# Eight unread products of 512 columns among the small products of tokens and gates by slot

## The chip, the cores and the metric

The program runs on all 8 cores of one Trainium2 chip. Each core works on 4 of the 32 sequences and none waits for another. The time is in microseconds on the device, that of the slowest core. All 8 cores load the same program, so an edit changes all of them.

## The reference, cut to what matters

A residual stream of 32 x 256 tokens of width 128 passes six sublayers. Two of them, the first and the third, are the same expert-choice layer: each of 8 experts picks 65 of the 256 tokens of a sequence by score, runs them through a small network, and adds the gated result back.

```
scores = softmax(x @ router_w.T)                     # b, s, e
gate_vals, sel_idx = top_k(swapaxes(scores), 65)     # b, e, 65
tokens = x[b_idx, sel_idx]
h = gelu(tokens @ w1[e] + b1[e]); y = h @ w2[e] + b2[e]
out = zeros_like(x).at[b_idx, sel_idx].add(y * gate_vals)
x = x + 0.5 * out
```

Between and behind them stand two attention layers (the second with a small dense network) and two layers in which each token chooses two experts.

## The kernel before, in words

Everything stays on chip between the sublayers, and each sublayer is a block with one hand-written program for each engine; semaphores order the engines against each other. The function `expert_choice` builds the expert-choice layer and is called twice, with the tags a (the first sublayer) and c (the third).

Within a layer the token choice ends on VectorE, which writes `at`, a matrix of ones and zeros (token by slot) for every sequence, chunk of 128 tokens and expert (line 1369), and `tg`, which holds for every token its number and its gate in two parts (lines 1507 to 1511). TensorE multiplies the tokens by `at` to gather them (line 1636), and ScalarE and VectorE store the result as `chosen_hi` and `chosen_lo` (lines 1387, 1389). Behind that TensorE follows a loop of 11 steps over the 8 experts, in this order in each step: `up(step)`, 12 products of 260 columns (lines 259 to 261, 4 chunks times three parts); in step 0 alone `turn_slots`; `turn(step-2)`, four transposes; `down(step-1)`, 12 products of 260 columns (lines 259 to 261 again); `scatter(step-3)`, eight products of 256 columns with 65 rows (line 1683). So the order around the slots is up(0), turn_slots, up(1), down(0), up(2), turn(0), down(1) and so on. Each function begins with its waits.

`turn_slots` (line 1687) is where the edit is. It turns the tokens' numbers and gates from "by token" to "by slot": for each of 4 sequences and 8 experts it makes two products, which load 65 columns of `at` as weights and stream 4 columns of `tg`, 64 in all. Its one wait is for `tg`, and its last product increments `s_slot`. VectorE waits for that in `store_slots` (line 1513), in step 0 of its own loop behind `rest_of_h(0)`, and copies the result to `tg_sum` (lines 1516 to 1519). From there on VectorE has, in program order, the rest of a late weight (line 253, layer a only), its half of the spread matrices (line 1378) and the bias of y (line 1526). GpSimd waits for the same copies to make its half of the spread matrices, which the scatter needs. Layer a also splits the weights of all 8 experts into two parts; layer c uses them again.

`ps_o` is the bank pair in which the scatter sums up. During the gather it holds gathered tokens of odd sequences; up(0) stands behind the wait for all of them to be stored. The scatter's first product in a bank is marked as the start of a sum.

Elsewhere the kernel has products whose result nobody reads, from the helper `keep_warm` (line 113), which streams 512 columns of `sel`. In expert_choice it is called in layer c only, ahead of the gather (8 and 10 products).

Of the kernel before, what the change touches and what calls it, by code (L numbers as in the profile page):

```python
# [19 lines left out]
P = 128  # L20
# [1280 lines left out]
def expert_choice(nc, tag, T, W, ahead, pool_first=None, loads=(), late_loads=(), start=None):  # L1301
# [19 lines left out]
    with ExitStack() as ctx:  # L1321
# [21 lines left out]
        ps_o = n.ps("ps_o", [P, 2, 512])  # L1343
# [224 lines left out]
        def _(pe):  # L1568
# [118 lines left out]
            def turn_slots():  # L1687
                pe.wait_ge(s_tg, 2)
                for b in range(BATCH):
                    for e in range(E):  # L1690
                        for c in range(CH):
                            ins = pe.matmul(by_slot[:, b, e, :], at[:, b, c, e, :], tg[:, c * BATCH + b, e, :], start=c == 0, stop=c == CH - 1)
                ins.then_inc(s_slot, 1)

            for step in range(E + 3):
                if step < E:
                    up(step)
                if step == 0:
                    turn_slots()
                if 2 <= step <= E + 1:  # L1700
                    turn(step - 2)
                if 1 <= step <= E:
                    down(step - 1)
                if step >= 3:
                    scatter(step - 3)
# [216 lines left out]
```

## Time and profile before

| | us |
|---|---|
| median of 3 runs | 634.36 (633.9 to 634.38) |
| the profiled execution's own time | 634.0 |
| its span (core 7, the slowest; cores 626.0 to 632.1) | 632.1 |
| TensorE products busy | 555.3 (88%) |
| TensorE weight loads busy | 459.1 (73%) |
| VectorE busy | 461.7 (73%) |
| ScalarE busy | 371.7 (59%) |
| GpSimd busy | 155.7 (25%) |

The profile shows one execution on its slowest core; other cores can be asked for. Times are counted from the first instruction of the core. A product's duration runs until its result has landed, so products overlap, and what a stream of them takes is read from the steps between their starts.
### The profile page before, as it was taken

The page shows a single profiled execution, that of the slowest core. Times are in us where ns is not written, and L with a number is a line of the kernel's source. Part 1 is how long each engine was busy: PE and PEld are TensorE (multiplying, and loading weights), DVE is VectorE, ACT ScalarE, POOL GpSimd, SP SyncE. Part 2 cuts the span into 40 slices and gives each one's busy share as a digit, 9 for nine tenths or more (in the row PEclk, how much of TensorE's full clock was granted, in tenths as well). Part 3 has the DMA queues.
Part 4 walks back from the last instruction along what each step waited for, and adds up shares of the span by engine and source line. Part 5 has one row for each costly group of instructions (what it writes and reads, how often), then busy time and mean ns, then how long its engine had stood idle before and what let it go on. Part 6 is the DMA issues. An engine that isn't in the chain of part 4 may idle for free. (4 is left out here: it accounts for less than half of the span.)

```text
span 632.1 us, 10024 instructions; the slowest of 8 cores (626.0 to 632.1 us)
## 1 busy us (share of the span) xinstructions
PE 555.3 (88%) x3544; PEld 459.1 (73%) x3544; DVE 461.7 (73%) x1122; ACT 371.7 (59%) x560; POOL 155.7 (25%) x146
## 2 busy tenths in 40 slices
PE   4399987999857998889999987999997959999996
PEld 3298866777636998667888856888876847888884
DVE  3859857777547386869999967676873476988885
ACT  2269525777622575577787834666654318777774
POOL 4686854010042344100000865101000120000000
PEclk9989969999976799798999999999999979999999
DMA  7421201111000000145633000100100001111111
GB/s 181 123 67 39 63 2 33 26 27 36 1 0 1 1 2 2 33 103 137 130 84 111 20 0 17 35 18 22 31 2 1 1 1 52 52 59 41 33 35 34
DMA packets 27943, 26.18 MB, mean 41 GB/s; under 512 B 4095, under 2 KB 21139, under 8 KB 27894
## 3 DMA queue, kind: packets, MB, share of 16 engines
q1 hardware_dynamic: 27894, 25.54, 15.1%
q8 instruction: 29, 0.48, 0.3%
q14 instruction: 20, 0.16, 0.1%
HBM read 21.27 MB, written 0.59 MB: 35 GB/s over the span
## 5 line engine op out<-in xcount | busy, mean ns | idle before, releaser
L668 DVE CUSTOM_DVE_ANT_0 ec_sums<-ec_ps_s,k_within 128x256 f32<-128x256 f32 x128 | 48.3, 421 | 20.9 <-PE ec_ps_s L849 20.4
L1035 ACT ACTIVATE ec_pT<-ec_ps_t 128x512 f32<-128x512 f32 x64 | 38.2, 599 | 31.3 <-PE ec_ps_t L871 30.3
L662 DVE TENSOR_REDUCE b_mx<-b_ps_s 128x2 f32<-128x512 f32 x64 | 43.2, 687 | 18.1 <-PE b_ps_s L849 18.0
L1035 ACT ACTIVATE b_pT<-b_ps_t 128x512 f32<-128x512 f32 x64 | 37.9, 598 | 20.7 <-PE b_ps_t L862 20.0
L432 ACT ACTIVATE f_h<-f_ps_h 128x1024 f32<-128x1024 f32 x36 | 36.8, 1028 | 17.9 <-PE f_ps_h L261 17.9
L432 ACT ACTIVATE d_h<-d_ps_h 128x1024 f32<-128x1024 f32 x36 | 36.6, 1027 | 15.4 <-PE d_ps_h L261 15.4
L442 ACT ACTIVATE d_hh<-d_h 128x1024 fp32r<-128x1024 f32 x36 | 37.2, 1057 | 7.1 <-DVE d_h L487 7.0
L442 ACT ACTIVATE f_hh<-f_h 128x1024 fp32r<-128x1024 f32 x36 | 38.0, 1062 | 5.0 <-DVE f_h L487 4.8
L862 PE MATMUL b_ps_t<-b_qm,b_kz 128*128 128x256 f32 x128 | 36.0, 317 | 3.5 <-DVE b_qm L676 2.2
L496 DVE TENSOR_TENSOR f_hl<-f_h,f_hh 128x1024 fp32r<-128x1024 f32 x32 | 38.8, 1222 | 0.1
L496 DVE TENSOR_TENSOR d_hl<-d_h,d_hh 128x1024 fp32r<-128x1024 f32 x32 | 37.9, 1221 | 0.3
L862 PE MATMUL ec_ps_t<-ec_qm,ec_kz 128*128 128x256 f32 x128 | 36.4, 315 | 1.3 <-DVE ec_qm L676 0.9
L849 PE MATMUL b_ps_s<-b_kz,b_qs 128*128 128x256 f32 x128 | 32.3, 286 | 3.0 <-DMA b_kz<-b_ks 2.0
L849 PE MATMUL ec_ps_s<-ec_kz,ec_qs 128*128 128x256 f32 x128 | 32.4, 286 | 2.6 <-DMA ec_kz<-ec_ks 1.5
L862 PEld LDWEIGHTS b_ps_t<-b_qm,b_kz 128*128 128x128 f32 x128 | 23.1, 188 | 13.0 <-ACT b_pT L1035 6.6
L259 PE MATMUL d_ps_y<-d_hh,k_stack_hi 128*128 128x512 f32 x72 | 29.1, 404 | 3.6 <-DVE d_hl L496 3.6
L1378 POOL TENSOR_SCALAR a_spread<-k_time,a_tg_sum 65x256 fp32r<-65x256 f32 x16 | 29.8, 1876 | 6.5 <-PE a_ps_o L1683 5.1
L862 PEld LDWEIGHTS ec_ps_t<-ec_qm,ec_kz 128*128 128x128 f32 x128 | 23.4, 189 | 8.8 <-ACT ec_pT L1035 5.6
L259 PE MATMUL d_ps_h<-d_xh,k_stack_hi 128*128 128x512 f32 x72 | 29.0, 402 | 0.6 <-ACT d_h L432 0.6
L259 PE MATMUL f_ps_h<-f_xh,k_stack_hi 128*128 128x512 f32 x72 | 28.7, 399 | 0.6 <-ACT f_h L432 0.6
L259 PE MATMUL f_ps_y<-f_hh,k_stack_hi 128*128 128x512 f32 x72 | 28.6, 397 | 0.7 <-DVE f_hl L496 0.7
L261 PE MATMUL d_ps_y<-d_hl,k_stack_hi 128*128 128x512 f32 x72 | 28.9, 401 | 0.0
(545 smaller groups left out, 1726.8 us busy)
## 6 DMA issues: line engine op xcount, KB each, us to landing
k_rawstack<-in_L_ffn_w SPq DMA_DIRECT2D x12, 256.0 KB, 3.5
k_rawstack<-in_L_ffn_routed_up SPq DMA_DIRECT2D x8, 256.0 KB, 2.8
k_rawstack<-in_L_ffn_routed_down SPq DMA_DIRECT2D x8, 256.0 KB, 3.2
d_gates_wide<-gate_rows SPq DMA_DIRECT2D x8, 256.0 KB, 5.2
d_xT<-gate_rows SPq DMA_DIRECT2D x8, 256.0 KB, 3.7
f_gates_wide<-gate_rows SPq DMA_DIRECT2D x8, 256.0 KB, 3.5
f_xT<-gate_rows SPq DMA_DIRECT2D x8, 256.0 KB, 3.4
b_kz<-b_ks SPq DMA_DIRECT2D x28, 64.0 KB, 2.0
```

The costliest lines, as they stand in the source:

```text
L259: pe.matmul(out, wa[cols], ma, start=first, stop=False)
L261: return pe.matmul(out, wa[cols], mb, start=False, stop=last)
L432: act.activation(h[m % 2][:, HALVES[half], :], ps_h[:, HALVES[half], :], ACT.Gelu).then_inc(s_gelu[half], 1)
L442: act.activation(hh[m % 2][:, HALVES[half], :], h[m % 2][:, HALVES[half], :], ACT.Copy, scale=0.5 if m < SHARED else 1.0).then_inc(s_hi[ha ...
L496: dve.tensor_tensor(dst, src, rounded.bitcast(F32), ALU.subtract).then_inc(s_lo[half], 1)
L662: ins = dve.tensor_reduce(mx[:, u, :], ps_s[:, head % 2, :, :], AX.X, ALU.max)
L668: ins = dve.tensor_tensor_reduce(sums[:, head % 2, c, :], ps_s[:, head % 2, c, :], dist["within"][:, c, :], 1.0, LOWEST, ALU.add, ALU.max, ...
L849: ins = pe.matmul(ps_s[:, head % 2, c, :], qs[n % 2][:, g, c * P:(c + 1) * P], kz[n % 3][:, g, h, :], start=True, stop=True)
L862: ins = pe.matmul(ps_t[:, head % 2, c, :], kz[n % 3][:, g, h, c * P:(c + 1) * P], qm[n % 2][:, g, :], start=c == 0 or dist is None, stop=d ...
L1035: act.activation(pT[:, head % (QUADS * HG), :, :], ps_t[:, head % 2, :, :], ACT.Exp, scale=SM_SCALE).then_inc(sem["probs"], 1)
L1378: ins = eng.tensor_scalar(spread[:, e % RING, b, :], T["time"][:, :], tg_sum[:, 0, k:k + 1], None, ALU.is_equal)
```

## The change

In `turn_slots`, behind the products of the third and of the sixth expert of each sequence, TensorE streams 512 columns of the first expert's rounded weights against 128 of them, into the first bank of `ps_o`. That makes eight such products in a layer, sixteen in the program. Nobody reads them, they wait for nothing and increment nothing; the last small product still carries the increment.

```diff
                     for e in range(E):
                         for c in range(CH):
                             ins = pe.matmul(by_slot[:, b, e, :], at[:, b, c, e, :], tg[:, c * BATCH + b, e, :], start=c == 0, stop=c == CH - 1)
+                        if e in (2, 5):
+
+                            wh = W["buffers"]["wh"][0]
+                            pe.matmul(ps_o[:, 0, :], wh[:, 0, 0:P], wh[:, 0, 0:512], start=True, stop=True)
                 ins.then_inc(s_slot, 1)
```

## Rows read from the trace of the kernel before

**Rows 1.** Span and mean granted clock of two of the cores.
```profile
core 1: 626.0 us, clock 0.956
...
core 7: 632.1 us, clock 0.954
```

**Rows 2.** TensorE in order of time, core 7, layer a: start us, us, what.
```profile
37.51 4.16 PE L1692 MATMUL a_ps_yt<-a_tg,a_at 128*65 128x4 f32 x64
41.52 0.57 PE L259 MATMUL a_ps_h<-a_chosen_hi,w_wh 128*128 128x260 f32 x1
41.89 0.42 PE L260 MATMUL a_ps_h<-a_chosen_hi,w_wl 128*128 128x260 f32 x1
...
44.05 0.42 PE L261 MATMUL a_ps_h<-a_chosen_lo,w_wh 128*128 128x260 f32 x1
...
45.75 0.29 PE L259 MATMUL a_ps_h<-a_chosen_hi,w_wh 128*128 128x260 f32 x1
```

**Rows 3.** The same, core 7, layer c.
```profile
209.22 5.06 PE L1692 MATMUL c_ps_yt<-c_tg,c_at 128*65 128x4 f32 x64
214.15 0.57 PE L259 MATMUL c_ps_h<-c_chosen_hi,w_wh 128*128 128x260 f32 x1
...
219.03 0.29 PE L259 MATMUL c_ps_h<-c_chosen_hi,w_wh 128*128 128x260 f32 x1
```

**Rows 4.** Core 7 by stretch: length, busy us of each engine, granted clock, DMA.
```profile
40.00:42.00 2.00, 2.00 (x26) 2.00 (x26) 1.37 (x3) 0.76 (x1) 0.67 (x4) 0.74 0.00 0
...
44.00:46.00 2.00, 2.00 (x18) 2.00 (x17) 0.52 (x3) 1.46 (x4) 2.00 (x3) 0.91 0.50 168
...
210.00:212.00 2.00, 2.00 (x34) 2.00 (x34) 0.45 (x1) 1.43 (x2) 0.00 (x0) 0.90 0.00 0
...
218.00:220.00 2.00, 2.00 (x17) 2.00 (x17) 0.77 (x2) 1.08 (x1) 2.00 (x3) 0.89 0.00 0
```

**Rows 5.** TensorE in order of time, core 1, layer a.
```profile
36.76 3.89 PE L1692 MATMUL a_ps_yt<-a_tg,a_at 128*65 128x4 f32 x64
40.52 0.37 PE L259 MATMUL a_ps_h<-a_chosen_hi,w_wh 128*128 128x260 f32 x1
40.72 0.28 PE L260 MATMUL a_ps_h<-a_chosen_hi,w_wl 128*128 128x260 f32 x1
...
42.03 0.28 PE L259 MATMUL a_ps_yt<-a_hh,w_wh 128*128 128x260 f32 x1
...
43.47 0.28 PE L259 MATMUL a_ps_h<-a_chosen_hi,w_wh 128*128 128x260 f32 x1
```

**Rows 6.** VectorE in order of time, core 7: its first read of the slots.
```profile
41.70 0.19 DVE L1516 COPY a_tg_sum<-a_ps_yt 65x32 f32<-65x32 f32 x1 [0.62 <-PE a_ps_yt L1692]
...
214.32 0.18 DVE L1516 COPY c_tg_sum<-c_ps_yt 65x32 f32<-65x32 f32 x1 [1.52 <-PE c_ps_yt L1692]
```

**Rows 7.** TensorE in order of time, core 7, products of 512 columns in later layers.
```profile
285.20 0.50 PE L259 MATMUL d_ps_y<-d_hh,k_stack_hi 128*128 128x512 f32 x1 [2.88 <-DVE d_hl L496]
...
286.69 0.60 PE L259 MATMUL d_ps_y<-d_hh,k_stack_hi 128*128 128x512 f32 x1
...
290.08 0.43 PE L261 MATMUL d_ps_h<-d_xl,k_stack_hi 128*128 128x512 f32 x1
...
522.76 0.39 PE L260 MATMUL f_ps_h<-f_xh,k_stack_lo 128*128 128x512 f32 x1
...
524.86 0.39 PE L260 MATMUL f_ps_h<-f_xh,k_stack_lo 128*128 128x512 f32 x1
```

**Rows 8.** Slots of layer c on core 1; layer a on core 6, then its layer c.
```profile
L1692 PE MATMUL c_ps_yt<-c_tg,c_at x64: 170/198/252, 206.9 to 211.6; 128*65 128x4 f32 x64
...
36.95 4.29 PE L1692 MATMUL a_ps_yt<-a_tg,a_at 128*65 128x4 f32 x64
...
46.45 0.42 PE L259 MATMUL a_ps_h<-a_chosen_hi,w_wh 128*128 128x260 f32 x1
...
L1692 PE MATMUL c_ps_yt<-c_tg,c_at x64: 170/198/252, 208.2 to 212.7; 128*65 128x4 f32 x64
```

## The prediction

> **What bounds the kernel now.** I read the cores first. Core 7 is one of the two slowest, with a span of 632.1 us, and core 1 is among the fastest with 626.0 [rows 1]. The sum is made on core 7, against the profiled execution's own 634.0 us: its span and 1.9 us around it. The median of the runs shown, 634.36, lies 0.36 above that, so the forecast carries as much doubt from that alone. A measurement of this kernel can tell about 0.2%, 1.27 us, from no change.
>
> Then I read the stretch around the small products on TensorE (line 1692), once in each expert-choice layer, with the granted clock. In layer a they start at 37.51 and end at 41.52; in layer c they take 209.22 to 214.15 [rows 2, 3]. The reader should see two things. First, TensorE has no gap there: it is busy 2.00 of every 2.00 us. Second, the granted clock falls in the middle of it all the same, from 2.4 to 1.2 GHz. Taking 1.00 before and 0.50 behind, the 0.74 of 40 to 42 puts the fall at 40.96, 3.45 us after the small products began; the 0.90 of 210 to 212 puts it at 211.6, 2.4 us after; the rises are at 44.36 and 218.44 by the same reckoning [rows 4]. What the engine did before each fall was load 65 columns and stream 4, again and again.
>
> What this costs is read from the same work at the high level. On core 1 the clock did not fall in layer a, and from the first small product, over the slots and 24 products of 260 columns (up(1) and down(0)), to the first product of up(2) it took 43.47 - 36.76 = 6.71 us [rows 5]. Core 7 took 45.75 - 37.51 = 8.24 in layer a and 219.03 - 209.22 = 9.81 in layer c [rows 2, 3]. So the fall costs core 7 1.53 and 3.10 us, and 4.63 is all that there is to win.
>
> The chain runs through here: VectorE's first read of the small products' result waited 0.62 and 1.52 us for TensorE [rows 6], and both spread operations, on VectorE and on GpSimd, wait for that read.
>
> **Prices.** At the high level a small product takes 3.76 / 64 = 0.0588 us and one of 260 columns (42.03 - 40.72) / 11 = 0.119 [rows 5]. At the low level, 64 less the 41 that fit into 2.4 us leaves 23 in 2.55, 0.111 each; a product of 260 columns takes (44.05 - 41.89) / 10 = 0.216 [rows 2 to 4]. A filler of 512 columns is priced by the same form elsewhere: (524.86 - 522.76) / 9 = 0.233 at the high level, (290.08 - 286.69) / 8 = 0.424 at the low one [rows 7]. Its weight load might lie bare: the first large product after the slots took 0.20 to the next instead of 0.119, 0.08 more [rows 5], at most 0.65 a layer. I take nothing, because the load of the small product behind a filler then lies under the filler; the 0.65 stays in the range. A gain from the filler itself is excluded: TensorE issues in order and there was no gap to fill.
>
> By the Trainium skill's page "TensorE: Matmul & The Clock Gate" (section "Wait — 56ns, not 53.3ns?") 512 columns take 2.5 ns over 512/2.4, about 216 ns; eight would cost 1.73 us. The rows' 0.233 is 8% above that, and the sum keeps 0.233.
>
> **The change part by part.** Each layer gets eight products: 8 x 0.233 = 1.87 us on TensorE at the high level, all of it on the path, since nothing covers a full engine. They carry no wait and no increment. The bank that they write was emptied before (up(0) stands behind those waits) and the first scatter product clears it again, so no new wait arises and no queue of SP or GpSimd is touched. What is late next is VectorE's read of the slots, with the weight split, the spreads and the bias add queued behind it, GpSimd's spreads and TensorE's own up(1).
>
> *Clock held throughout*: 64 x 0.0588 + 1.87 = 5.63 for the slots, 0.08 and 24 x 0.119 = 2.86 to up(2): 8.57 us. Against 8.24 that is +0.33 in layer a, against 9.81 it is -1.24 in layer c. So even then the sum on core 7 is -0.9 us.
>
> *Layer a, forecast*: I expect the fall still to come, since between the fillers the engine does what it did before each fall, and fillers make up only a third of the slots' time (2 x 0.233 of 1.41 per batch). A row shows that large products near by don't exclude a fall: at 285.20 TensorE came out of a pause of 2.88 us, streamed six products of 512 columns without a gap, and at 286.69 the next one already took the low level's 0.40 [rows 7]. If the fall comes 3.45 us after the start, as now, 38 small products and 5 fillers are done; 26 x 0.111 + 3 x 0.424 = 4.16 are left, and the slots end at 7.61 instead of 4.01. The clock rose 2.84 us after the large products began in layer a and 4.29 after in layer c [rows 2 to 4]. With 2.84, 13 products run low and 11 high (1.30): up(2) at 11.75, +3.5 us. The ends are +0.33 (held) and, with no rise before up(2), 7.61 + 24 x 0.216 = 12.8, +4.6; I take +3.5, as it goes by the same layer's rise.
>
> How much of it arrives? Core 7 is 1.53 later at up(2) than core 1, and its next slots come 209.22 - 37.51 = 171.7 after these, against 170.1 on core 1: 1.6, the whole. Core 6 is 9.50 - 6.71 = 2.79 later and its next slots come 171.2 after, 1.1: four tenths [rows 2, 3, 5, 8]. I take 0.8, nearer to the core that sets the end: **+2.8 us**.
>
> *Layer c, forecast*: there the fall now comes 2.4 us after the start. In these 2.4 us there will be three fillers, behind nine to twelve large products, so I expect this fall to be passed over and the next to come about where the slots end, at 5.63, after a stretch that held nothing but slots and fillers. Then up(2) comes at 5.63 + 2.84 + 1.30 = 9.77 or, with the rise after 4.29, at 5.63 + 4.29 + 0.49 = 10.41: 10.1, **+0.3 us**. The ends are -1.24 (held) and a fall at 2.4 as now: 36 x 0.111 + 5 x 0.424 = 6.12 left, slots to 8.5, up(2) between 12.7 and 13.3, +3.2.
>
> **Sum**: 634.0 + 2.8 + 0.3 = **637.1 us**, slower.
>
> **The rivals.**
> *Held in both layers* (the other side). Place: the slots; price: 8.57 to up(2) in each. It decides if the granted clock stays at 1.00 from the first filler to up(2) in both layers: 0.33 x 0.8 - 1.24 = -1.0, 633.0 us. For it: fillers are the kind of work under which the clock rose at 44.36 and 218.44. Against it: a third of the time is not what stood there. By the page's section "What's actually happening" the gate follows how busy the engine has been and activity releases the throttle; an engine kept busy without a gap would by that hold the clock, and 633.0 is its time. The trace agrees for the rises; at the falls the busy share was 2.00 of 2.00, so busy in this sense is not enough. Chance 0.10.
> *Held in layer c alone*: 2.8 - 1.24 = +1.6, 635.6. For it: c's slots start soon after large products and end before large products. Chance 0.16.
> *Falls early in both*: 2.8 + 3.2 = +6.0, 640.0. Then the first three fillers in c do nothing. Chance 0.10.
> *Forecast, but a late fall of the slowest core does not recur*: core 7's fall at 286.69 runs eight products at 0.424 instead of 0.233, 1.5 us; if work that comes some 3 us later meets no such fall, it is 635.6. Nothing in the trace says which core would have one. Chance 0.14.
>
> **How the numbers follow.** The forecast has 0.50. Range: 634.6 to 639.6; it takes in the forecast with its ends (bare loads +1.3 in two layers, passing on 0.4 to 1: 635.7 to 639), the two cases at 635.6 and their doubt of 1 us downward; it leaves out *held in both* and most of *early in both*. Faster by over 0.2% (below 633.1): about half of *held in both*, 0.06. Within 0.2% (to 635.6): the rest of it and about half of the two cases that end on that border, 0.19. Slower: 0.75.
>
> **What would show each step.** Sixteen products of 512 columns on the new line at steps of 0.233, or 0.42 where the clock is low. Slots of 7 to 8 us in layer a and 5.6 to 6 in layer c; if both read 5.6 with a clock of 1.00, *held* is true. up(2) at 11.7 and 10.1 us after the first small product on core 7. VectorE's wait for the slots grows from 0.62 to about 4 us in layer a, and to about 2.2 in layer c. The next slots come some 2.8 us later than 209.22. I am wrong if the clock of 40 to 46 reads 1.00 on the cores where it fell, or if layer a's delay is gone by the next slots.

## The result, and the profile after

The changed kernel takes 639.44 us against 633.9 for the kernel before: a ratio of 1.0081, with a 95% interval of 1.006 to 1.0102. It is slower, 2.3 us above the forecast of 637.1 and 0.2 us below the upper end of its range (639.6). The ratios here compare fast runs with fast runs: in some executions of either kernel the cores of one die show a lower granted clock and the time is some per cent longer, and these are left out (the profile of weave below is one, and only its cores 4 to 6 are read). The profiled execution took 639.82 us. Its slowest core is now core 6; core 7, on which the sum was made, is one of the faster ones. The cores, as in [rows 1]:

```profile
core 3: 629.2 us, clock 0.962
...
core 6: 638.0 us, clock 0.951
core 7: 630.2 us, clock 0.961
```

TensorE in order of time on core 6, layer a (answers to [rows 2]); L1692 are the small products, L1696 the added ones:

```profile
36.55 0.46 PE L1692 MATMUL a_ps_yt<-a_tg,a_at 128*65 128x4 f32 x6
36.88 0.48 PE L1696 MATMUL a_ps_o<-w_wh 128*128 128x512 f32 x1
37.19 0.46 PE L1692 MATMUL a_ps_yt<-a_tg,a_at 128*65 128x4 f32 x6
37.51 0.47 PE L1696 MATMUL a_ps_o<-w_wh 128*128 128x512 f32 x1
37.83 0.70 PE L1692 MATMUL a_ps_yt<-a_tg,a_at 128*65 128x4 f32 x10
...
40.93 0.78 PE L1696 MATMUL a_ps_o<-w_wh 128*128 128x512 f32 x1
41.50 1.20 PE L1692 MATMUL a_ps_yt<-a_tg,a_at 128*65 128x4 f32 x10
...
44.73 0.56 PE L259 MATMUL a_ps_h<-a_chosen_hi,w_wh 128*128 128x260 f32 x1
45.09 0.42 PE L260 MATMUL a_ps_h<-a_chosen_hi,w_wl 128*128 128x260 f32 x1
...
50.07 0.41 PE L259 MATMUL a_ps_h<-a_chosen_hi,w_wh 128*128 128x260 f32 x1
```

From 36.55 to 37.83 there are 12 small products and two added ones: (1.28 - 12 x 0.0588) / 2 = 0.287 us for an added one at the high level, and 41.50 - 40.93 = 0.57 at the low one. The slots take 8.17 us (4.01 on core 7 before) and up(2) comes 13.52 us after the first small product. Core 7 itself fell later, 5.06 us after the start: slots 6.86 us, up(2) after 12.07. Over the eight cores the slots of layer a take 6.2 to 8.4 us and the clock falls 3.4 to 5.9 us after their start.

The same in layer c (answers to [rows 3]): slots 6.33, up(2) after 10.53. Six of the other cores read within 0.05 us of that up(2); core 2, with a fall at 4.0 us, reads 12.11.

```profile
211.93 0.47 PE L1692 MATMUL c_ps_yt<-c_tg,c_at 128*65 128x4 f32 x6
...
217.44 0.63 PE L1696 MATMUL c_ps_o<-w_wh 128*128 128x512 f32 x1
...
218.26 0.57 PE L259 MATMUL c_ps_h<-c_chosen_hi,w_wh 128*128 128x260 f32 x1
...
222.46 0.28 PE L259 MATMUL c_ps_h<-c_chosen_hi,w_wh 128*128 128x260 f32 x1
```

Core 6 by stretch (answers to [rows 4]; the granted clock is the third number from the right):

```profile
40.00:42.00 2.00, 2.00 (x14) 1.62 (x14) 0.12 (x1) 0.00 (x0) 0.00 (x0) 0.53 0.00 0
44.00:46.00 2.00, 2.00 (x11) 1.80 (x12) 1.03 (x4) 0.00 (x0) 0.80 (x1) 0.50 0.00 0
46.00:50.00 4.00, 4.00 (x20) 4.00 (x20) 1.67 (x3) 3.04 (x6) 4.00 (x5) 0.50 0.51 131
...
216.00:218.00 2.00, 2.00 (x22) 1.60 (x22) 0.00 (x0) 0.00 (x0) 0.00 (x0) 0.90 0.00 0
218.00:220.00 2.00, 2.00 (x13) 2.00 (x12) 1.38 (x5) 0.05 (x1) 1.20 (x2) 0.50 0.00 0
...
220.00:222.00 2.00, 2.00 (x15) 2.00 (x15) 0.00 (x0) 1.57 (x4) 2.00 (x3) 0.75 0.00 0
```

In layer a the 0.53 puts the fall at 40.12, 3.57 us after the first small product, and the clock is still at 1.2 GHz when down(0) ends. In layer c the early fall of [rows 4] is gone on all eight cores; on core 6 the clock falls at 217.6, 5.7 us after the start, and is back at 221. VectorE's first read of the slots (answers to [rows 6]):

```profile
44.90 0.19 DVE L1516 COPY a_tg_sum<-a_ps_yt 65x32 f32<-65x32 f32 x1 [4.79 <-PE a_ps_yt L1692]
...
218.44 0.19 DVE L1516 COPY c_tg_sum<-c_ps_yt 65x32 f32<-65x32 f32 x1 [2.95 <-PE c_ps_yt L1692]
```

Layer d, core 6 (answers to [rows 7]): a pause for VectorE, then a fall to the low level, as core 7 alone had it before. Cores 1, 4 and 5 show one too.

```profile
288.45 0.50 PE L259 MATMUL d_ps_y<-d_hh,k_stack_hi 128*128 128x512 f32 x1 [2.52 <-DVE d_hl L496]
...
289.64 0.63 PE L260 MATMUL d_ps_y<-d_hh,k_stack_lo 128*128 128x512 f32 x1
```

So after the first comparison three things could make up the 5.5 us: layer a, layer c, and late falls on more cores.

### The profile page after: what moved, and what is told of

It reads as the page before. It is cut to its first block and busy times, and to the rows that moved or that the text cites. A ratio compares the mean times of both kernels' runs of the same rounds, so it can differ in the third digit from the quotient of the medians.

```text
span 638.0 us, 10056 instructions; the slowest of 8 cores (629.2 to 638.0 us)
## 1 busy us (share of the span) xinstructions
PE 561.6 (88%) x3560; PEld 463.5 (73%) x3560; DVE 463.1 (73%) x1122; ACT 371.7 (58%) x560; POOL 152.6 (24%) x146
## 5 line engine op out<-in xcount | busy, mean ns | idle before, releaser
L1035 ACT ACTIVATE b_pT<-b_ps_t 128x512 f32<-128x512 f32 x64 | 38.0, 596 | 21.5 <-PE b_ps_t L862 20.8
L862 PE MATMUL b_ps_t<-b_qm,b_kz 128*128 128x256 f32 x128 | 37.6, 328 | 2.9 <-DVE b_qm L676 2.1
L849 PE MATMUL b_ps_s<-b_kz,b_qs 128*128 128x256 f32 x128 | 33.8, 295 | 2.9 <-DMA b_kz<-b_ks 1.9
L1378 POOL TENSOR_SCALAR a_spread<-k_time,a_tg_sum 65x256 fp32r<-65x256 f32 x16 | 28.1, 1770 | 13.3 <-PE a_ps_o L1683 7.8
L260 PE MATMUL d_ps_y<-d_hh,k_stack_lo 128*128 128x512 f32 x72 | 29.6, 411 | 0.0
```

The lines of the kernel that those rows point to most:

```text
L260: pe.matmul(out, wb[cols], ma, start=False, stop=False)
L849: ins = pe.matmul(ps_s[:, head % 2, c, :], qs[n % 2][:, g, c * P:(c + 1) * P], kz[n % 3][:, g, h, :], start=True, stop=True)
L862: ins = pe.matmul(ps_t[:, head % 2, c, :], kz[n % 3][:, g, h, c * P:(c + 1) * P], qm[n % 2][:, g, :], start=c == 0 or dist is None, stop=d ...
L1035: act.activation(pT[:, head % (QUADS * HG), :, :], ps_t[:, head % 2, :, :], ACT.Exp, scale=SM_SCALE).then_inc(sem["probs"], 1)
L1378: ins = eng.tensor_scalar(spread[:, e % RING, b, :], T["time"][:, :], tg_sum[:, 0, k:k + 1], None, ALU.is_equal)
```

## The experiments

The times of a group of runs are compared with the kernel before on the same chip. For each profile I also took, over the eight cores, the mean time from up(0)'s first product to up(2)'s (the first small product comes 1.51 us after up(0)'s), the mean time at the low clock in the 16 us behind up(0)'s first product, and the mean from layer a's up(0) to layer c's. This is worked out from the rows of all cores, one profile a line:

```
                layer a: low, up(2)    layer c: low, up(2)    a to c
before             3.0    9.52            6.8   11.33          171.10
before_again       5.1   10.42            4.3   10.16          170.72
cover_before       6.0   10.94            2.6    9.39          171.31
c_only             4.7   10.26            4.3   12.41          171.36
a_only             7.7   14.00            6.8   11.33          173.95
after              7.7   13.96            3.8   12.24          174.16
after_again        6.0   13.21            3.8   12.23          174.18
cover              7.3   13.77            3.4   12.03          173.89
narrow             6.4   11.95            6.8   12.08          172.69
spare              6.4   11.53            5.5   11.20          172.16
behind             5.1   12.42            6.4   13.02          173.62
sixteen            0.0   12.72            0.0   12.72          173.83
early              2.6    8.67            5.5    9.91          170.29
```

**One layer at a time.** Only layer a, then only layer c, gets its eight products:

```
-                        if e in (2, 5):
+                        if start and e in (2, 5):       # a_only
+                        if not start and e in (2, 5):   # c_only
```

> The eight fillers stand in layer a alone; layer c is as before. Theory (the clock falls all the same and the fillers then run low too): on most cores the granted clock falls 3.4 to 5 us after the first small product and stays low for 6.8 to 10.2 us, up(2) comes 12.0 to 13.7 us after the first small product instead of 6.7 to 9.5, the next slots come 173 to 175.5 us after these instead of 170 to 172, layer c reads 9.8; time about +3.5 us, 637.4. Rival (the products' own price and nothing else): 8 x 0.29 = 2.3 us, up(2) at 9.0 to 10.5, 636.2. Rival (the delay is taken up before layer c): up(2) later, but the next slots 170 to 172 after these, 633.9.

> The eight fillers stand in layer c alone; layer a is as before. Theory: the fall that came 2.4 us after the first small product is passed over, the clock falls near the end of the slots and stays low for 3.4 us instead of 6.8; up(2) at 10.5 instead of 9.8, so +0.7 us or less, 633.9 to 634.6. Rival (the products' own price): +2.3 us, 636.2. Rival (held): up(2) at 9.0, -0.8 us, 633.1.

Measured: a_only 636.83 us, 1.0045 [1.0029, 1.006]; c_only 636.64 us, 1.0035 [1.0017, 1.0053]. Of 634.4 these are 2.9 and 2.2 us, and their sum, 5.1, is the whole change. Layer a costs what the forecast gave it, and its up(2) comes 12.5 us after the first small product on average, past the 9.0 to 10.5 of a rival that counts the products alone. Layer c, forecast at +0.3, costs almost as much: the clock did there what the theory of c_only said (no early fall, low for 3.4 us on six of eight cores, up(2) at 10.5 on these), but the time is not its 633.9 to 634.6; it is near the 636.2 of the rival that counts the products alone. Its up(2) stands only 1.08 later than in the first profile before (12.41 against 11.33): the profiled row does not carry the 2.2 us. That became the open question.

**More of them.** A product of 512 columns behind every odd expert, 16 a layer:

```
-                        if e in (2, 5):
+                        if e % 2 == 1:
```

> Twice the fillers, behind every second expert, in both layers. Theory (it is how much the engine streams that holds the clock): the clock stays at 1.00 from the slots to up(2) on nearly all cores; up(2) = 64 x 0.0588 + 16 x 0.29 + 0.08 + 2.86 = 11.3 us after the first small product in both layers, below the 12 to 13.5 that eight fillers gave in layer a, +3.0 in layer a and +1.5 in layer c over before, 637 to 638.5. Rival (small products bring the fall whatever stands between): the clock falls again and up(2) comes 15 us or later, 643 or more.

Measured: 640.85 us, 1.0112 [1.0086, 1.0138]. By stretch, core 0, layers a and c:

```profile
34.00:56.00 22.00, 20.67 (x178) 18.60 (x179) 13.28 (x21) 14.33 (x26) 13.44 (x14) 1.00 0.25 73
204.00:224.00 20.00, 18.89 (x163) 16.87 (x163) 8.49 (x21) 10.98 (x22) 6.46 (x6) 1.00 0.00 1
```

The clock stays at 2.4 GHz on all eight cores in both layers, and up(2) comes 11.2 us after the first small product everywhere. So *held* exists, at twice the number; but against a stretch that holds without them (6.71 us on core 1 in [rows 5]) it pays 11.2 - 6.7 = 4.5 us a layer, to save 3.1 at most (9.81 - 6.71, the early fall). The Trainium skill's page "TensorE: Matmul & The Clock Gate" (section "What's actually happening") says that activity releases the throttle. The sixteen agree with that (1.00 on all eight cores); the slots of the changed kernel, where TensorE was busy 2.00 of 2.00 us and the clock read 0.53, fell all the same. The theory's clock and up(2) came true, its time of 637 to 638.5 did not: from layer c's first product of up(0) to the end the cores take 424.9 us, 3.7 more than without added products (421.2, the mean of four profiles), of which up(2) carries 2.2. Part of the rest lies between 250 and 266, where the granted clock reads 0.68 on every core and 0.79 with eight: a low spell longer by (0.79 - 0.68) x 2 x 16 = 3.5 us, 1.8 us of work. A held clock in layer c is not its cause: the run behind, below, has the same 0.68 on every core after a fall in layer c, and the cores of before_again and cover_before that held it there have the shorter spell. What lengthens it stays open.

**Columns or instructions.** The added products keep their places but have 4 columns (narrow), or repeat the small product before them (spare):

```
-   pe.matmul(ps_o[:, 0, :], wh[:, 0, 0:P], wh[:, 0, 0:512], start=True, stop=True)
+   pe.matmul(ps_o[:, 0, 0:4], wh[:, 0, 0:P], wh[:, 0, 0:4], start=True, stop=True)         # narrow
+   pe.matmul(ps_o[0:CAP, 0, 0:4], at[:, b, 0, e, :], tg[:, b, e, :], start=True, stop=True)  # spare
```

> The eight products of the change stay where they are and are issued in the same order, but read and write 4 columns in place of 512. Theory (the columns cost, directly and through the clock; the eight instructions by themselves do not): each costs about a small product, 0.059 us, some 0.5 us a layer; the clock of layers a and c does what it did before the change (layer c: low for 6.8 us from 2 to 4 us after up(0)'s end, up(2) 9.8 to 10.4 us after the first small product; layer a: up(2) 8.2 to 9.0 us behind it on most cores), and the time is 634 to 635.5 us. Rival (any eight more products, or the change of operands between small and other products, lengthen the slots and prolong the low clock): layer a's up(2) at 10.5 us or later on most cores, and a time of 637 us or more.

> The eight products of the change are in their places, but each is a repeat of the small product before it (4 columns, the small product's own kind of weights) in place of one of 512 columns with weights of an expert. Theory (a longer stretch of TensorE with few columns costs more than its own length, through the clock, and what the narrow run lost was 0.11 us for each of the eight, half of it the second load of weights between two kinds): the slots are 8 x 0.059 = 0.5 us longer, half of what the narrow run added; up(2) on average 0.5 to 1.5 us later than before in layer a, time 1 to 3 us over before, about half of narrow's. Rival 1 (nothing but the direct cost): 0.9 us in all, at most 635.5. Rival 2 (eight instructions more, whatever their kind, do it): as narrow, 638 us or more.

Measured: narrow 1.0077 [1.0041, 1.0113], a wide interval from five runs; spare 1.0038 [1.0024, 1.0052]. TensorE in order of time on core 1 of narrow, at the high level:

```profile
36.66 0.47 PE L1692 MATMUL a_ps_yt<-a_tg,a_at 128*65 128x4 f32 x6
36.99 0.25 PE L1696 MATMUL a_ps_o<-w_wh 128*128 128x4 f32 x1
37.10 0.49 PE L1692 MATMUL a_ps_yt<-a_tg,a_at 128*65 128x4 f32 x6
37.46 0.25 PE L1696 MATMUL a_ps_o<-w_wh 128*128 128x4 f32 x1
37.57 0.73 PE L1692 MATMUL a_ps_yt<-a_tg,a_at 128*65 128x4 f32 x10
```

An added product with 4 columns takes (0.91 - 12 x 0.0588) / 2 = 0.10 us, a repeated small one 0.06 (on core 3 of spare the slots last 4.22 at the high level: (4.22 - 3.76) / 8). So of the 0.287, some 0.10 is there whatever the columns. That is 0.04 more than a repeated small product, which loads 65 columns of weights and not 128; I put the difference down to a load that nothing covers, but no run separates it. The theory of the narrow run fell: hardly a column was added, and the time is not within 634 to 635.5. Its rival's numbers came true: the ratio is that of 637 us or more, and up(2) of layer a came 10.7 us or more after the first small product on five cores, 9.1 on three. A longer stretch of small products can meet more low clock: in five of narrow's sixteen stretches (two layers on eight cores) the clock stayed low for 10.2 us, and in the 64 stretches of an unchanged layer never for more than 6.8. In the means this is not clear of the spread: 6.4 us in layer a against 3.0 to 6.0 in four unchanged profiles, 6.8 in layer c against 2.6 to 6.8. Spare came between, as its theory had it.

**The place.** The eight run in a row behind the slots:

```
-                        if e in (2, 5):
-                            wh = ...; pe.matmul(...)
                 ins.then_inc(s_slot, 1)
+                for _ in range(8):
+                    wh = ...; pe.matmul(...)
```

> The eight products of 512 columns run in a row behind the 64 small ones, ahead of up(1), instead of among them. Theory (what the change costs is mostly that slots with such products among them are long and still fall to the low clock): eight in a row cost 8 x 0.233 = 1.9 us at the high clock and 3.4 to 3.7 us at the low one; the slots themselves are as before, 4.0 us in layer a and 4.7 us in layer c; the clock comes back no later than before plus one step of 3.4 us; up(2) about 10.1 us after the first small product in layer a on most cores and 11.6 us in layer c, the time about 637 us. Rival (the place is of no account, only the eight products are): as with the change, up(2) 12 to 13.5 us and 10.5 us, the time 639.4 us. Second rival (columns next to up(1) bring the clock back early): up(2) within 2.0 us of before in both layers, 635.5 us.

Measured: 638.06 us, 1.0055 [1.0038, 1.0073]; up(2) 10.1 us after the first small product on four cores of layer a and 11.7 on the others, 11.7 in layer c on seven. The theory's numbers for up(2) hold on half the cores of layer a and on nearly all of layer c; the time is 1 us over its 637. Core 0, layer a:

```profile
41.33 3.76 PE L1696 MATMUL a_ps_o<-w_wh 128*128 128x512 f32 x8
44.89 0.42 PE L259 MATMUL a_ps_h<-a_chosen_hi,w_wh 128*128 128x260 f32 x1
...
48.39 0.28 PE L259 MATMUL a_ps_h<-a_chosen_hi,w_wh 128*128 128x260 f32 x1
```

In a row at the low level they take 3.56 / 8 = 0.445 each, against 0.57 between small products. The interval of this ratio overlaps that of the change, so a gain from the place is not shown.

**Work in place of filling.** The 64 small products without any added one, in ten groups among the products of 260 columns of up(0), up(1) and down(0) (VectorE's order follows):

```
+            slots(weave[c])     # 6 or 7 small products, then three of 260 columns
             ins = three(pe, ps_h[:, c, 0:NW], ...)
```

> No fillers. The 64 small products stand in ten groups of 6 or 7 between the large products of up(0), up(1) and down(0), and VectorE reads the slots behind the rest of h for expert 1 and ahead of the bias of y. Theory: useful large products hold the clock at 1.00 for nothing; from the first product of up(0) to the first of up(2) 36 x 0.119 + 64 x 0.0588 + 10 x 0.055 = 8.6 us in both layers instead of 9.8 (a, core 7) and 11.3 (c); about -3 us, 630.9. Rival (VectorE's reads come some 3 us later and the bound moves there): up(2) at 8.6, but the first scatter no earlier than now, 633 to 634. Rival (the clock falls all the same): 11 us or more in both, slower than before.

Measured: 635.33 us, 1.0021 [0.9999, 1.0042]: no gain, and not the theory's 630.9. On cores 5 and 6 the clock held through layer a (up(2) 9.17 and 9.19 us after up(0)), on core 4 it fell at 42.0 for 6.8 us (10.54). So the woven order does not hold the clock for sure, and it has a price of its own: where it held it took 0.94 us longer than the order of before where that holds (8.23), and 0.6 longer than the 8.6 expected.

**The late fall.** Five products of 512 columns in the pause of layer d, in the changed kernel (cover) and in the one before (cover_before):

```
+                if first_time and m == SHARED + 1:
+                    pe.wait_ge(s_gT, UNITS)
+                    for _ in range(5):
+                        pe.matmul(ps_g[:, 0, :], wh[0][:, 0, 0:P], xh[:, 0:512], start=True, stop=True)
                 if m >= 1:
                     down(m - 1)
```

> The changed kernel, and in layer d five products of 512 columns that nobody reads, between up(3) and down(2), where TensorE stood still for 2.2 to 3.2 us on the cores whose clock then fell for 3.4 us (at 285.8 to 290.8). Theory (the slowest core of the changed kernel is the one that also has this pause and this fall): the five take 5 x 0.233 = 1.2 us out of the pause, no core falls at 280 to 295, cores that had paused lose no more time for it, the cores that had no pause get up to 1.2 us longer; the slowest core, and so the time, is about 1.7 us shorter than the changed kernel's 639.4: 637.7 us. Rival (the late fall is not what sets the slowest core, or comes anyway): 639.4 to 640.6 us.

> The kernel before the change, with only the five products of 512 columns in layer d between up(3) and down(2). Theory (as for the run with both): the fall at 286.7 that the slowest core alone showed goes, worth 1.7 us less what the five cost cores without a pause, up to 1.2 us: 632.2 to 634 us, the likeliest 633. Rival (no fall is avoided, or the five only add): 634.5 to 635.6 us.

Measured: cover 639.95 us, 1.0076 [1.0048, 1.0104]; cover_before 633.18 us, 0.9994 [0.9969, 1.0019]. The five shortened the pause but did not end it where it was longest. Core 4 of cover:

```profile
285.90 1.33 PE L415 MATMUL d_ps_g<-d_xh,k_stack_hi 128*128 128x512 f32 x5
289.46 0.80 PE L259 MATMUL d_ps_y<-d_hh,k_stack_hi 128*128 128x512 f32 x1 [2.23 <-DVE d_hl L500]
290.05 0.63 PE L260 MATMUL d_ps_y<-d_hh,k_stack_lo 128*128 128x512 f32 x1
```

Two cores (1 and 4) still fell near 288, in cover_before core 5 fell at 281.5, and neither time moved: cover_before's 633.18 lies where its theory put it, but the ratio shows no gain. My theory for this pair is not borne out; whether a pause fully covered would help was not tried. What cover_before did show lay elsewhere: its layers a and c are the code of before, and yet five of its eight cores kept the full clock through layer c (up(2) 8.23 us after up(0)). The expectation of the last pair of runs calls them six, a miscount.

**A shorter stretch.** In the kernel before, 12 of the 64 small products go into the 0.84 us in which TensorE waits ahead of up(0), into columns of a bank that VectorE reads before up(0) gets to it:

```
+            slots(range(SOON), soon)          # SOON = 6 pairs of sequence and expert
             pe.wait_ge(s_chosen, BATCH)
...
+            if not e and c == 3:
+                pe.wait_ge(s_sum, 3)
```

> The kernel before, with no added products: 12 of the 64 small products (the first six pairs of batch row and expert) run ahead of up(0), where TensorE waits 0.84 us for the last chosen tokens, into a bank that VectorE reads before up(0) writes it again; their inputs are made 0.3 us earlier on VectorE, the other 52 stay where they were. Theory (what bounds this place is the length of the slots, and a shorter stretch of few columns also shortens the low clock): direct gain 12 x 0.059 = 0.7 us a layer, 1.4 us in both; the clock low for no longer than before, on some cores one step of 3.4 us less in layer c; time 631 to 633 us. Rival (the twelve delay up(0), or VectorE's three small operations and the wait ahead of up(0)'s last quarter do): 634 to 636 us.

Measured: 634.07 us, 1.0016 [1.0003, 1.003]. Up(2) is earlier by 0.6 to 1.6 us in each layer (8.67 and 9.91 against 10.29 and 10.55, the means below), and the time is not lower; it is the rival's. Where that gain goes was not settled; no version here beats the kernel before.

**The same two kernels again**, to ask whether the first profile of before was a typical one:

> The kernel before, unchanged, profiled a second time. In its first profile layer c fell to the low clock on all eight cores for 6.8 us and its up(2) began 11.3 us after up(0); in the run cover_before, whose layers a and c are the same code, six of eight cores kept the full clock in layer c (8.23 us) and layer a was low for 6.0 us instead of 3.0. Theory (where the clock falls in the slots differs from one execution of the same code to the next, so that the first profile was no typical one): the eight cores' mean of up(2) in layer c lies clearly under 11.3 us or that of layer a clearly over 9.5 us, or both; the two means sum to 20 to 21.5 us; time within 0.2% of before. Rival (the first profile is typical, and the five products of the other run changed something): within 0.3 us of 9.5 and 11.3 us again.

> The changed kernel, unchanged, profiled a second time. Theory (with the eight products the clock does nearly the same in every execution: low for 7.3 to 7.7 us in layer a and 3.4 to 4.3 us in layer c, as in the three profiles that have had them so far): mean up(2) 13.8 to 14.0 us after up(0) in layer a and 12.0 to 12.4 us in layer c, the time 1.006 to 1.010 of before. Rival (the first profile was a slow draw): layer a's mean under 13 us, the time under 1.006.

Measured: before_again 634.36 us, 0.9992 [0.9967, 1.0018]; after_again 638.64 us, 1.0075 [1.0047, 1.0103]. Cores 0 and 1 of before_again, layer c:

```profile
core 0: us, PE busy (x) PEld busy (x) DVE busy (x) ACT busy (x) POOL busy (x), PEclk, DMA share, GB/s
...
204.00:224.00 20.00, 19.87 (x194) 19.50 (x194) 14.89 (x26) 14.29 (x27) 10.11 (x9) 1.00 0.01 2
core 1: us, PE busy (x) PEld busy (x) DVE busy (x) ACT busy (x) POOL busy (x), PEclk, DMA share, GB/s
...
204.00:224.00 20.00, 19.10 (x162) 18.59 (x162) 9.66 (x20) 12.47 (x24) 5.46 (x6) 0.83 0.01 1
```

In the first profile this stretch read 0.83 on all eight cores. Here two hold 1.00, two read 0.91 and four 0.83. The two means of up(2) sum to 20.58, inside the theory's 20 to 21.5. With the added products the stretch of layer c is nearly the same each time (12.03 to 12.41 in four profiles); layer a of after_again, 13.21, lies under the 13.8 that I expected.

**The balance.** In the four profiles in which a layer is as before, the means are 4.7 us low and up(2) at 10.29 in layer a, 5.1 and 10.55 in layer c. In the four with the eight products they are 7.15 and 13.74, 3.8 and 12.23. Eight at 0.287 are 2.30; half of the change in low time is what the clock adds:

```
layer a: 2.30 + (7.15 - 4.7) / 2 = 3.5   measured 13.74 - 10.29 = 3.45
layer c: 2.30 + (3.8 - 5.1) / 2 = 1.65   measured 12.23 - 10.55 = 1.68
```

The same sum with the prices of the other runs (0.8 us a layer for narrow, 0.5 for spare, 8 x 0.233 for behind, 4.5 for sixteen) comes within 0.15 us of their up(2) in both layers, for sixteen within 0.3. It says what a low clock costs, not why the clock falls where it does.

From layer a to layer c the four with the change take 174.05 on average, the others 171.12: 2.9. From layer c's up(0) to the end they take 423.3 against 421.2: 2.1. That is 5.0 us together; after_again's runs give a mean core 4.7 us longer than before's and a slowest core 5.0 longer, 632.6 and 636.9 against 627.9 and 631.9.

## Why the prediction was right or wrong

**Direction: right. Mechanism: right in part.** The fall came in layer a, on core 6 3.57 us after the start (forecast 3.45), the early fall of layer c was passed over, and the next came at 5.7 (forecast: about where the slots end, 5.63). But the sum was made on core 7, and there the fall of layer a came at 5.06; that core 6 matches the forecast's fall so closely is luck, as the cores spread from 3.4 to 5.9. The sum named +3.1 us and the change is 5.1 by the ratio, so the time stayed inside the range only by the margin left for bare loads; the largest error, layer c's, was not what that margin was for, and that part is luck. The clock of 40 to 42 read 0.53, so *held in both* was out.

**The price of an added product: too small.** The step "I take nothing" for a bare weight load failed: 0.287 at the high level, not 0.233, and 0.57 between small products at the low level, not 0.424. That is 0.43 us a layer at the high level, inside the 0.65 that the range kept.

**Layer a: right in size, by two errors that cancel.** On core 7 up(2) came 12.07 us after the first small product (forecast 11.75); on core 6 no rise came before up(2) and it was 13.52, over the stated end of 12.8 because of the dearer products (slots of 8.17, not 7.61). The eight cores' mean is 13.74 - 1.51 = 12.23, 0.5 over the forecast; but core 7's 8.24 as the time before was as much below the mean of the four profiles, 10.29 - 1.51 = 8.78. Passing on: the mean passes on 2.9 of 3.45, and 2.8 was forecast. On core 7 itself it was four tenths: its slots stand 173.2 us apart, 1.5 more than before, with up(2) 3.8 later.

**Layer c: the failed step.** The sum set 10.1 against core 7's 9.81 and got +0.3. The 10.1 was nearly right (10.53 on core 6). The 9.81 was not: it is what layer c takes when the clock falls at 2.4 us, which all eight cores did in that profile and in a_only's, four in before_again and three in cover_before. The mean of four profiles is 10.55 - 1.51 = 9.04, so the change costs 1.7 there, 2.1 to the end, and c_only measures 2.2 in all. The four profiles come from at least three chips; that executions on one chip differ too is seen in eight executions of before_again, in which core 0's mean clock over the program goes from 0.951 to 0.974 and its span from 629.3 to 619.6 us. The prediction saw that a fall differs between cores; it did not ask whether it differs between executions.

**VectorE's wait**: 3.47 and 2.69 on core 7 and 4.79 and 2.95 on core 6, forecast about 4 and 2.2 on core 7. **The late fall**: the rival that core 7's does not recur was right on core 7 and wrong for the slowest core, which had one instead (core 6). How many cores fall near 285 to 292 varies (one before, four after, one in after_again), and the ratio is the same at 1.0081 and 1.0075, so it is no part of the change that these runs can show.

## What to carry to other kernels

Work added to keep a clock up has to be paid in full where TensorE has no gap: here eight products cost 2.3 us a layer and gave back 0.65 in layer c, in layer a they met 1.2 us more of lost clock, and the sixteen that did hold the clock cost 4.5. Before a difference of a few us is put down to where the clock falls, take a second profile of the unchanged kernel: a fall that all eight cores show in one execution can be missing in the next. A large product between small ones can cost more than a row of equal products shows: 0.287 us here against 0.233.

## What was not expected of the hardware

- The same code of layer c, with TensorE busy all the time, held 2.4 GHz there on none of eight cores in two profiles (before and a_only), on two in a third (before_again) and on five in a fourth (cover_before).
- Eight products of 4 columns, 0.10 us each, cost in the ratio about as much as eight of 512 columns (1.0077 and 1.0075 to 1.0081): in layer c the wide ones go with 3.8 us of low clock, where the one profile of narrow has 6.8. The interval of narrow is wide, and its layers alone (up(2) 1.7 and 1.5 us later than the means) do not account for all of its time; that part stays open.
- In sixteen and in behind the low spell near 252 us lasted 10.2 us on every core, against 6.8 in before and with eight products among the small ones. It does not go with the clock in layer c, which held in the one and fell in the other.
